# Early columns of B and C: half of the states spread by GpSimd, half through DRAM, and the first scan moved ahead of a warm sum

## The diff under test

The early columns of states 0 to 7 no longer pass through DRAM: four small DMAs put their rows on partitions 0, 32, 64 and 96 of a staging area, and GpSimd copies each row to all partitions with 16 `partition_broadcast` operations, in the front, ahead of its two operations on `s4_rows`. The early columns of states 8 to 15 are loaded through DRAM in the front, in four groups of two; the scan part loads late columns only. VectorE runs the first scan ahead of the warm sum of state 2.

```diff
-EARLY_FROM, LATE_FROM, IN_FRONT = (0, 1, 2, 4, 6, 8, 12), (6, 8, 12), 5
+STAGED, SPREAD = 4, 8
+EARLY_FROM, LATE_FROM = (8, 10, 12, 14), (6, 8, 12)
+def stage_bc(eng, b_rows, c_rows, stage, g, done):
+    n = slice(STAGED * g, STAGED * g + STAGED)
+    for rows, to in ((b_rows, stage[0]), (c_rows, stage[1])):
+        eng.dma_start(to[0:P:P // STAGED, g], rows[n]).then_inc(done, DMA)
 # front part
+        EARLY_ROW, STAGES = WARM - BC_LATE, SPREAD // STAGED
+        stage = (room_r[:, 0:STAGES * 2 * EARLY_ROW].rearrange("p (g x t) -> p g x t", g=STAGES, x=2),
+                 swp0[:].rearrange("p h v -> p (h v)")[:, 0:STAGES * EARLY_ROW].rearrange("p (g t) -> p g t", g=STAGES))
 # sync, front
                     sp.wait_ge(ssm_ok, 1)
+                    for g in range(STAGES):
+                        stage_bc(sp, halves_of(ssmT[R:R + N])[:, :, BC_LATE:], ssmT[R + N:RBC, WARM + BC_LATE:], stage, g, st_ld)
                     sp.dma_start(halves_of(a["bc_scr"])[:, :, BC_LATE:], halves_of(ssmT[R:RBC, :])[:, :, BC_LATE:]).then_inc(keep["bc_st"], DMA)
...
-            for g, lo in enumerate(EARLY_FROM[:IN_FRONT]):
-                load_bc(sp, a["bc_scr"], keep["b_bc"], keep["c_bc"], slice(BC_LATE, WARM), lo, EARLY_FROM[g + 1], keep["bc_ld"][g])
+            for g, lo in enumerate(EARLY_FROM):
+                load_bc(sp, a["bc_scr"], keep["b_bc"], keep["c_bc"], slice(BC_LATE, WARM), lo, (*EARLY_FROM, N)[g + 1], keep["bc_ld"][g])
 # gpsimd, front
+            pool.wait_ge(st_ld, DMA * 2 * STAGES)
+            for n in range(SPREAD):
+                g, q = divmod(n, STAGED)
+                for to, row in ((halves_of(keep["b_bc"][:, n]), stage[0]), (keep["c_bc"][:, n], stage[1])):
+                    pool.partition_broadcast(to[..., BC_LATE:], row[32 * q:32 * q + 1, g]).then_inc(spread, 1)
+            pool.wait_ge(spread, 2 * SPREAD)
             pool.wait_ge(res_ld, DMA)
 # sync, scan part
             sp.dma_start(halves_of(a["bc_scr"])[:, :, late], halves_of(ssmT[R:RBC, :])[:, :, late]).then_inc(bc_st, DMA)
-            load_early(IN_FRONT)
             sp.wait_ge(bc_st, DMA)
             load_late(0)
             sp.dma_start(w_g[:, 0], a["w_g"][0]).then_inc(wg_ld[0], DMA)
             load_late(1)
-            load_early(IN_FRONT + 1)
             load_late(2)
 # vector, scan part
-            for k in range(PAIR + 1):
+            for k in range(PAIR):
                 warm(k)
...
+                    if k == 0:
+                        dve.wait_ge(wexp_ok, PAIR + 1)
                     scan(p)
+                    if k == 0:
+                        warm(PAIR)
```

More of the change, by code:

```diff
@@ L199, in front_part @@
         CST = 12
-        res_ld = sem("res_ld")
+        res_ld, st_ld, spread = sem("res_ld"), sem("st_ld"), sem("spread")
         block = ctx.enter_context(nc.Block())
@@ L777, in load_wo @@
                              ).then_inc(wo_ld[x], DMA)
-            def load_early(g):
-                load_bc(sp, a["bc_scr"], b_bc, c_bc, slice(BC_LATE, WARM), EARLY_FROM[g], (*EARLY_FROM, N)[g + 1], keep["bc_ld"][g])
             def load_late(g):
```

## What the kernel has to compute

```python
h = concat([s4_conv_kernel(x), txt], axis=1)          # tokens x 1024
# selective-scan mixer, on layernorm(h)
u, gate = split(ln @ W_in.T);  u = silu(causal_conv4(u) + conv_b)
dt, Bm, Cm = split(u @ Wx.T, [64, 80])                 # 64 + 16 + 16 columns, each RMS-normalised
delta = softplus(dt @ Wdt.T + dt_bias)
def step(state, xs):                                   # state: 2048 channels x 16 states
    state = exp(d_t * A) * state + (d_t * u_t) * B_t
    y_t = sum_n state[:, n] * C_t[n]
h = h + (y + u * D) * silu(gate) @ W_out.T
# then a routed low-rank FFN on layernorm(h), added to h
```

## Baseline

| | |
|---|---|
| median of 3 runs | 717.31 us (716.76 to 770.35) |
| profiled execution | 719.81 us |
| its span, slowest core (core 5) | 718.0 us (cores 705.1 to 718.0) |
| VectorE busy | 605.3 us, 84% |
| TensorE busy | 595.6 us, 83% |
| GpSimd busy | 402.3 us, 56% |
| ScalarE busy | 417.1 us, 58% |
| VectorE busy, 202 to 250 us | 24.7 of 48 us |

### Profiler output for the unedited kernel

The page is one execution under the profiler, slowest core; times in us unless marked ns, Lnnn a source line. Parts: engine busy times, 40 slices in busy tenths (PEclk is TensorE's granted clock), DMA queues, the critical chain, the costliest instruction groups (busy, mean ns, idle before and its releaser), DMA issues. The chain is left out here.

```text
span 718.0 us, 8344 instructions; the slowest of 8 cores (705.1 to 718.0 us)
## 1 busy us (share of the span) xinstructions
PE 595.6 (83%) x2234; PEld 327.4 (46%) x2234; DVE 605.3 (84%) x1187; ACT 417.1 (58%) x1008; POOL 402.3 (56%) x172
## 2 busy tenths in 40 slices
PE   3999989999755486777778998888989689999897
PEld 2743444468633243443434544544444345554543
DVE  5999999249744689999999999999999999986632
ACT  2740104215364368786787887887888878862210
POOL 1180000010033598899799898989889979971100
PEclk9999999999986659998999999999999989999999
DMA  8222323157787503411001012021003300003501
GB/s 249 84 81 70 97 68 88 34 167 207 145 145 145 124 0 92 145 32 31 1 31 31 1 42 78 21 72 32 31 0 105 85 20 31 0 1 97 187 29 45
DMA packets 28800, 52.93 MB, mean 74 GB/s; under 512 B 5264, under 2 KB 16784, under 8 KB 28368
## 3 DMA queue, kind: packets, MB, share of 16 engines
q1 hardware_dynamic: 28032, 49.81, 26.0%
q10 hardware_dynamic: 720, 2.58, 1.2%
HBM read 50.46 MB, written 1.92 MB: 73 GB/s over the span
## 5 line engine op out<-in xcount | busy, mean ns | idle before, releaser
L956 POOL TENSOR_TENSOR drive<-du,raw_bc 128x1280 f32<-128x1280 f32 (+1 forms) x97 | 263.2, 2730 | 83.3 <-DVE du L978 45.2
L994 DVE TENSOR_TENSOR_SCAN pair<-pair,drive 128x642 f32<-128x642 f32 x96 | 143.8, 1498 | 0.0
L1120 PE MATMUL y_ps<-s4T,ident 128*128 128x320 f32 x256 | 90.8, 480 | 44.0 <-DVE s4T L1000 43.9
L868 ACT ACTIVATE pair<-span,a_par 128x320 f32<-128x320 f32 x256 | 125.1, 519 | 0.0
L1120 PE MATMUL y_ps<-prod,ident 128*128 128x320 f32 x256 | 93.0, 490 | 36.1 <-DVE prod L1000 36.1
L604 PE MATMUL u_ps<-xnT,w_place 128*128 128x512 f32 (+1 forms) x304 | 115.0, 538 | 2.2 <-DMA w_place<-in_w_u 1.3
L859 ACT ACTIVATE warm_decay<-span,a_par 128x320 f32<-128x320 f32 x128 | 67.0, 524 | 60.2 <-DVE warm_decay L988 60.2
L1120 PEld LDWEIGHTS y_ps<-s4T,ident 128*128 128x128 f32 x256 | 48.3, 203 | 89.9 <-DVE s4T L1000 71.8
L1120 PEld LDWEIGHTS y_ps<-prod,ident 128*128 128x128 f32 x256 | 49.7, 207 | 81.4 <-DVE prod L1000 61.8
L1062 PE MATMUL dt_ps<-xnT,w_g_sb 128*128 128x320 f32 x256 | 86.5, 448 | 0.0
L956 POOL TENSOR_TENSOR w_place<-du,raw_bc 128x1280 f32<-128x1280 f32 x32 | 78.5, 2452 | 7.3 <-DVE pair L994 3.7
(11 more groups left out here) (250 smaller groups left out, 858.9 us busy)
## 6 DMA issues: line engine op xcount, KB each, us to landing
w_place<-in_w_u SPq DMA_DIRECT2D x32, 512.0 KB, 4.0
w_g_sb<-in_w_g SPq DMA_DIRECT2D x16, 512.0 KB, 4.0
w_place<-in_w_out SPq DMA_DIRECT2D x4, 1280.0 KB, 9.7
w_place<-in_w_out SPq DMA_DIRECT2D x3, 1024.0 KB, 8.0
w_place<-in_rows ACTq DMA_DIRECT2D x4, 512.0 KB, 6.5
w_a_sb<-in_w_a SPq DMA_DIRECT2D x1, 2048.0 KB, 13.3
w_b_sb<-in_w_b SPq DMA_DIRECT2D x1, 2048.0 KB, 18.2
raw_bc<-bc_scr SPq DMA_DIRECT2D x4, 372.0 KB, 11.6
```

The source lines that it names most:

```text
L868: act.activation(by_state(p)[:, x, 1:], span[:, c % 2, step], ACT.Exp, scale=a_par[:, k:k + 1]).then_inc(fexp_ok, 1)
L956: pool.tensor_tensor(to, steps_u, rows, ALU.mult).then_inc(drive_ok, many)
L994: dve.tensor_tensor_scan(states[p % 2], states[p % 2], drive[p % RING_U][:, 1], 0.0, ALU.mult, ALU.add).then_inc(scan_ok, 1)
L1120: mm = pe.matmul(y_ps, ident[:], prod[p % RING_C][:, x], start=False, stop=(n == N - 1 and x == PAIR - 1))
```

## Measured

Run time went down by 1.4%.

The changed kernel takes 708.1 us (median of 4 runs, 707.14 to 709.36) beside 717.1 us of the kernel before: ratio 0.986, 95% interval 0.9827 to 0.9894 (the two medians alone give 0.9875, inside it). That is 9 us less, faster beyond the interval but not by 2%. The time lies in the predicted range, 6 us above the predicted 702. The ratios, and the times of the kernels further down, leave out executions in which one die was slower at a lower granted clock or the whole took over 1.5% longer, and one of the four of the kernel before was such (770.35 us).

What follows compares the result with a forecast made beforehand. The prediction took rows of B and C still arriving from DRAM to bound the scan stage's start, not arithmetic. 717.3 - 15 (waits) - 1 (scan order) + 1 (DMA issues) = 702.3 us; predicted 702, between 696 and 713 us.

Steps and rivals of the forecast that it cites:

- The main cause: Start of the scan stage: rows of B and C still arriving from DRAM bind it; early-column loads leave the stage.
- that term, 15 us: Start of the scan stage: about 15 of VectorE's 18.4 us of waits for GpSimd's drives should go.
- GpSimd's work in the front, "it ends near 201 us": Front: broadcasts 7.8 us, as much again for 16 launches, 4.1 us for two s4_rows operations; ends near 201 us.
- the 1 us put on four more DMA issues: Added cost of the change: four more DMA issues may cost 1 us.
- The new order of the first scan: Start of the scan stage: scanning before the third warm sum takes perhaps 1 us of the 2.2 us wait for ScalarE.
- The strongest way to the other side: Front: 16 broadcasts at 2.45 us each end it at about 224 us, kernel about 724; slower by over 2% had 0.08.

## Afterwards

### Why the prediction was right, and why 6 us were missing

**The main cause was named rightly.** The prediction held that the rows of B and C of later states, still arriving from DRAM, bound the first chunk of the scan, and that taking the early-column loads out of that stage would gain most of those waits. The kernel before with nothing but those loads left out takes 0.9835 of its time (interval 0.9812 to 0.9859), 708.6 us for 720.4. The stretch from the second to the eighth scan falls there from 31.6 to 21.7 us, a mean over the eight cores, and to 21.3 us in the changed kernel. The trace shows the mechanism too. The late columns of states 6 to 15 come in three groups. On core 5 before, their last rows landed at 220.2, 231.1 and 244.2 us, the first and the last right behind early columns in the same queue, and each time GpSimd began the drive that needs them 0.1 us later. After the change they landed at 212.2, 218.2 and 221.5 us, where the prediction had estimated 214, 222 and 228. VectorE has almost no slack behind it (it is busy for 98 to 99.5% of the time between 300 and 600 us on core 5 before), so the delay that is saved here is saved at the end.

**The size of that term, 15 us, was one core's.** It was summed from the waits of core 5, the slowest of the eight. That core did save 15.2 us in this stretch (36.5 to 21.3), and its span fell by 16.0 us. But two cores had waited little before, and saved 3.8 us (core 0) and 2.9 us (core 1) by the same count. The mean is 10.3 us. And the time is that of the slowest core. In the profiled execution after the change this is core 4, whose front ends at 204.6 us beside a mean of 201.2, and not the one that had waited longest.

**The step that failed was GpSimd's work in the front, "it ends near 201 us".** The prediction had the rows staged by 181 us, gave the 16 broadcasts 15.6 us and the two elementwise operations on s4_rows behind them 4.1 us, and put nothing between the two kinds of operation. The staging and the broadcasts were quicker than that. The first broadcast began at 176.6 us on core 5, and the 16 took only 9.9 us (9.1 to 11.3 on the others). But between the last of them and the next elementwise operation GpSimd stood still for 10.7 to 15.3 us on the eight cores, a price that no row of the kernel before could have shown, since that one has no broadcast. On core 5 the broadcasts ended at 186.4 us, 10 us ahead of the estimate, and the elementwise operations at 203.2, 2 us behind it, so that the end near 201 us was almost met by two errors that cancel. That was luck. At that place the trace has two instructions MODIFY_POOL_CONFIG of GpSimd's sequencer, and when the elementwise operations were put ahead of the broadcasts both they and the hold-up turned up ahead of the next elementwise operation instead, in the scan part, where the first drive began 7.0 to 9.1 us behind the barrier and on seven cores 1.0 to 3.1 us behind its data. The pair stands at each change between the two kinds and nowhere else but at the start of the kernel, so the hold-up is read as a switch of GpSimd's code between two kinds of operation. The Trainium skill, "GPSIMD Engine Reference", section 2.1, says that GpSimd's routines can be loaded at run time, and puts the load ahead of the first call of a newly loaded one at about 6 us with no instruction visible in the profile. The trace agrees with the kind and shows more time: 10.7 to 15.3 us beside the loads of the front, and at most 7.0 to 9.1 us in the scan part.

**What it cost.** Where GpSimd's two late operations end last, the front ends 203 to 206 us into the span. VectorE waits 3.0 us at the barrier between the two parts on average (0.8 before), and on four cores some of its own last operations are stretched beside GpSimd's. TensorE, idle for 3.4 to 6.7 us on the seven cores concerned, then runs its first products at the lower of its two clock levels, a pair in 1.40 us in place of 0.77 (the granted clock was 0.50 on core 5 between 204 and 206 us). That makes `du`, the step size times u from which the first drive is formed, 1.3 us later on average. In the four kernels whose wait at the barrier averaged 0.4 to 0.8 us (the kernel before among them) `du` came late on one to three of the eight cores, in the changed kernel on seven. Together the start of the scan is 4.2 us late, and the 1 us put on four more DMA issues can't be told apart in it. With staging and broadcasts left out the kernel takes 703.6 us, 0.9784 of its time before (0.9758 to 0.9811), where the changed kernel takes 0.986, about 5 us for the spreading by these times. By the mean span of the eight cores over the executions counted it is 4.4 us (703.3 and 698.9), and 3 us against the kernel before without its early loads (700.3).

**The new order of the first scan** was put at 1 us. The second scan comes 0.4 us earlier by it, and with the old order put back the stretch behind it is 0.4 us shorter, so by the eighth scan nothing is left. The time with the old order, 0.9887 (0.9853 to 0.9921), isn't distinct from the changed kernel's.

**What stood in no term.** The stretch from the eighth to the last scan is 3.0 us shorter after the change. Without it the forecast would have missed by some 9 us and not by 6. The prediction also gave its highest chance, 0.52, to a gain of over 2%, and what came had 0.40.

**The strongest way to the other side** was that each broadcast takes 2.45 us and 16 of them hold the front until 224 us. They took 0.49 to 0.82 us each but for the first (up to 3.15 us on one core). A late end of the front did come, but from the switch, and with 3.0 us at the barrier on average in place of 22.

**Left open.** Why the later chunks are 3.0 us shorter (2.0 us in the kernel before without the early loads) was not tried. Whether the switch takes 13 us rather than 8 because its code comes through the same DMA engines as the front's loads was not separated. On one core of the kernel with a small operation behind the broadcasts it took 8.2 us although the DMA engines were busy for 93% of that time. Two attempts to win the 4 us back (that small operation, 0.9866, and more idle products of TensorE, 0.9897) changed the trace as expected on most cores and not the time beyond its noise. With the elementwise operations ahead of the broadcasts the kernel took 0.9831 (0.9797 to 0.9865), whose interval overlaps the changed kernel's. Its mean span over all four executions, 700.7 us, is below the 703.3 of the changed kernel, so a gain is likely but not shown in the time of the slowest core.

### What to carry to other kernels

An engine that is idle isn't free for a new kind of operation. Count what comes behind the new operation on that engine until the next barrier, and a switch back to the old kind (10.7 to 15.3 us here). When time is that of the slowest core, read a wait on all cores before it goes into the sum, and ask which core will be slowest afterwards. A queue of loads ahead of a stage is worth shortening only until the stage's compute sets the pace; past that the start of the stage is what counts. Here the stretch that had taken 24.2 to 36.5 us took 21.3 us on all eight cores, and what then separated the changed kernel from the one without staging and broadcasts was its later start.

### What the runs showed of the hardware

- GpSimd's broadcast of one partition's row to 128 took 0.68 to 0.82 us for 2 x 186 elements and 0.49 to 0.64 us for 186, but for the first of a kernel, which took 0.84 to 3.15 us in the changed one. Beside them VectorE's convolution was slower: six of its operations of 128x262 took 3.53 us on core 5 in place of 2.49.
- The change from broadcasts to elementwise operations held GpSimd for 10.7 to 15.3 us on eight cores. The waits show it only as idle time ("issue") before the next operation. The rows of that operation's line show a pair of MODIFY_POOL_CONFIG at its start.
- VectorE's TENSOR_SCALAR of 96x262 took 2.32 us in place of 0.29 while GpSimd ran a TENSOR_TENSOR of 128x1024, and ended within 0.2 us of it. The Trainium skill, "GPSIMD Engine Reference", section 8, says that GpSimd shares its SBUF interfaces with VectorE and names VectorE's two-port mode as a case of contention; this row agrees that there is contention, and no run here shows whether the operation ran in that mode.
- Whether TensorE's first products of the scan part ran at full clock differed from core to core within one execution: in the changed kernel the core that had idled 2.11 us had its pair of products in 0.77 us, those that had idled 3.44 us or more in 1.40 us, but in the kernel before two cores took 1.40 us after 0.30 us of idleness.
